# Three head quads of a batch share one accumulator of weighted values, at shifted rows

## The diff under test

Quads 0, 1 and 2 of a batch accumulate together in bank 6 for twelve steps. The values of a head lie in the middle of a longer row of zeros, and a window of 32 columns is taken from it at an offset, so that quad 0 lands in rows 0 to 8, quad 1 in 9 to 17 and quad 2 in 18 to 26 of a head's 32 rows, with zeros added to the others. Quad 3 is alone. Copies, turns and normalisations stand after quads 2, 3, 6 and 7 only; a normalisation is one reciprocal and two multiplications, one for each half of the rows. The weighted values wait for a copy only where an accumulation opens.

```diff
--- before.py
+++ after.py
@@ -43,6 +43,9 @@
 LAST = STEPS + LAG2 + LAGV + 1
 NX = B * NE
 AHEAD = 5
+SHIFT = HD2 + 1
+VAT = 2 * SHIFT
+CLOSES = (2, 3, 6, 7)
 FFN_FROM = STEPS
 EPS = 1e-5
 GATE = 1.702
@@ -117,7 +120,7 @@
         qparts = sb("qparts", [P, SLOTS, T], bf16)
         kst = sb("kst", [P, NPAIR, B * SK], bf16)
         qst = sb("qst", [P, NPAIR, B, S], bf16)
-        vaug = sb("vaug", [P, B * NKT, H2, 32])
+        vaug = sb("vaug", [P, B * NKT, H2 + 1, 32])
         m2 = sb("m2", [P, NT, H2])
         nmr = sb("nmr", [P, 2, 2, 2])
         nmq = sb("nmq", [P, 2, 2, 2, HD2, 2], bf16)
@@ -198,7 +201,7 @@
         gu3_ready, th_ready, u3_ready, bup_ready = sem("gu3_ready"), sem("th_ready"), sem("u3_ready"), sem("bup_ready")
         nmq_ready = sem("nmq_ready")
 
-        m7_full, m7_read = sem("m7_full"), sem("m7_read")
+        m7_full, m7_read, o2_half = sem("m7_full"), sem("m7_read"), sem("o2_half")
         st_ps, p2_ready = sem("st_ps"), sem("p2_ready")
         pv_step, oq_ready = sem("pv_step"), sem("oq_ready")
         lg_ready, ex_ready, cw_ready = sem("lg_ready"), sem("ex_ready"), sem("cw_ready")
@@ -209,7 +212,12 @@
 
         block = ctx.enter_context(nc.Block())
 
-        turned_at = lambda g: (g - LAG2 - LAGV - 4) // 4 if g >= LAG2 + LAGV + 4 and (g - LAG2 - LAGV) % 4 == 0 else None
+        def turned_at(g):
+            u, rest = (g - LAG2 - LAGV - 4) // 4, (g - LAG2 - LAGV) % 4
+            return u if rest == 0 and u in CLOSES else None
+        group = {u: k for k, u in enumerate(CLOSES)}
+        slot = lambda u: u % QUADS % 3
+        opens = lambda u: u % QUADS in (0, 3)
 
 
         X1_STEP = 6
@@ -350,7 +358,7 @@
                 nc.gpsimd.tensor_tensor(rstd[:, 0, 2 * b:2 * b + 2], veps[:, 0, 2 * b:2 * b + 2], mhalf[:, 0:2], ALU.pow).then_inc(rstd_ready, 1)
             pool.wait_ge(vaug_clear, 2)
             pool.wait_ge(xn_ready, NT)
-            nc.gpsimd.memset(vaug[:, :, :, HD2:HD2 + 1], 1.0).then_inc(vaug_ones, 1)
+            nc.gpsimd.memset(vaug[:, :, 0:H2, VAT + HD2:VAT + HD2 + 1], 1.0).then_inc(vaug_ones, 1)
 
             for b in range(B):
                 pool.wait_ge(d_x[b], 16)
@@ -437,7 +445,7 @@
 
                 act.wait_ge(v2_ps, b + 1)
                 act.wait_ge(vaug_ones, 1)
-                nc.scalar.activation(vaug[:, NKT * b:NKT * (b + 1), :, 0:HD2],
+                nc.scalar.activation(vaug[:, NKT * b:NKT * (b + 1), 0:H2, VAT:VAT + HD2],
                                      psb(CV_BANK[b]).rearrange("p (t h d) -> p t h d", t=NKT, d=HD2), ACT.Copy).then_inc(vaug_ready, 1)
 
             def outputs1(b):
@@ -500,9 +508,9 @@
             def out_quad(u):
 
                 act.wait_ge(pv_step, 4 * u + 4)
-                if u >= 2:
-                    act.wait_ge(m7_full, use["outputs", u - 2] + 1)
-                nc.scalar.activation(oq[:, u % 2, :], ps[:, 6, 0:S], ACT.Copy).then_inc(oq_ready, 1)
+                if group[u] >= 2:
+                    act.wait_ge(m7_full, use["outputs", CLOSES[group[u] - 2]] + 1)
+                nc.scalar.activation(oq[:, group[u] % 2, :], ps[:, 6, 0:S], ACT.Copy).then_inc(oq_ready, 1)
 
             def max_rows(u):
 
@@ -542,7 +550,7 @@
                         max_rows(k)
                 if LAG2 <= g < STEPS + LAG2:
                     exponentials(g - LAG2)
-                if g >= LAG2 + LAGV and (g - LAG2 - LAGV) % 4 == 3:
+                if g >= LAG2 + LAGV and (g - LAG2 - LAGV) % 4 == 3 and (g - LAG2 - LAGV) // 4 in CLOSES:
                     out_quad((g - LAG2 - LAGV) // 4)
                 for kind, k in uses_at(g):
                     if kind not in ("maxima", "outputs"):
@@ -749,13 +757,15 @@
             def head_outputs(u):
 
                 b, quad = unit(u)
+                first, n = (0, 3) if slot(u) else (3, 1)
                 dve.wait_ge(m7_full, use["outputs", u] + 1)
                 o = ps[:, M7, 0:S].rearrange("p (i k c) -> p i k c", i=2, c=32)
-                link(nc.vector.reciprocal(rs2[:, 2 * b:2 * b + 2, 4 * quad:4 * quad + 4], o[:, :, :, HD2]))
-                nc.vector.tensor_tensor(o2[:, 2 * b:2 * b + 2, 32 * quad:32 * quad + 32].rearrange("p i (k d) -> p i k d", d=HD2),
-                                        o[:, :, :, 0:HD2],
-                                        rs2[:, 2 * b:2 * b + 2, 4 * quad:4 * quad + 4].unsqueeze(3).to_broadcast([P, 2, 4, HD2]),
-                                        ALU.mult).then_inc(m7_read, 1)
+                r = rs2[:, 2 * b:2 * b + 2, 4 * first:4 * (first + n)].rearrange("p i (q k) -> p i k q", k=4)
+                link(nc.vector.reciprocal(r, o[:, :, :, HD2:SHIFT * n:SHIFT]))
+                for i in range(2):
+                    nc.vector.tensor_tensor(o2[:, 2 * b + i, 32 * first:32 * (first + n)].rearrange("p (q k d) -> p k q d", k=4, d=HD2),
+                                            o[:, i, :, 0:SHIFT * n].rearrange("p k (q c) -> p k q c", c=SHIFT)[:, :, :, 0:HD2],
+                                            r[:, i, :, :].unsqueeze(3).to_broadcast([P, 4, n, HD2]), ALU.mult).then_inc(m7_read if i else o2_half, 1)
 
             def expert_half(n):
 
@@ -1000,9 +1010,10 @@
                     last = [mm(ps[0:4 * HD2, M7, j * P:(j + 1) * P], nmq[:, b % 2, j, :, :, :].rearrange("p s j g -> p (s j g)"), identb,
                                start=True, stop=True) for j in two][-1]
                 if kind == "outputs":
-                    pe.wait_ge(oq_ready, b + 1)
-                    last = [nc.tensor.transpose(at(j), oq[:, b % 2, j * P:(j + 1) * P], identf) for j in two][-1]
+                    pe.wait_ge(oq_ready, group[b] + 1)
+                    last = [nc.tensor.transpose(at(j), oq[:, group[b] % 2, j * P:(j + 1) * P], identf) for j in two][-1]
                 if kind == "o2T":
+                    pe.wait_ge(o2_half, 2 * (b + 1))
                     last = [nc.tensor.transpose(at(j), o2[:, 2 * b + j, :], identf) for j in two][-1]
                 if kind == "y2":
                     last = [mm(at(j), o2T[:, (2 * b + j) * P:(2 * b + j + 1) * P], xcol("wo"), start=True, stop=True) for j in two][-1]
@@ -1084,16 +1095,19 @@
 
             def weighted_values(g):
 
-                b, quad = unit(g // 4)
+                u = g // 4
+                b, quad = unit(u)
                 step = g % 4
-                if step == 0 and g >= 4:
-                    pe.wait_ge(oq_ready, g // 4)
+                if step == 0 and opens(u) and u:
+                    pe.wait_ge(oq_ready, sum(c < u for c in CLOSES))
                 if quad == 0 and step == 0:
                     pe.wait_ge(vaug_ready, b + 1)
                 pe.wait_ge(p2_ready, 2 * g + 2)
+                v = vaug[:, b * NKT + step, :, :].rearrange("p h c -> p (h c)")
                 for k in range(4):
-                    last = mm(ps[32 * k:32 * k + 32, 6, 0:S], vaug[:, b * NKT + step, 4 * quad + k, :], pT2[:, g % RING, k, :],
-                              start=(step == 0), stop=(step == NKT - 1))
+                    at = 32 * (4 * quad + k) + VAT - SHIFT * slot(u)
+                    last = mm(ps[32 * k:32 * k + 32, 6, 0:S], v[:, at:at + 32], pT2[:, g % RING, k, :],
+                              start=(step == 0 and opens(u)), stop=(step == NKT - 1 and u in CLOSES))
                 last.then_inc(pv_step, 1)
 
 
@@ -1122,7 +1136,7 @@
                     pe.wait_ge(d_dn, 32)
                     pe.wait_ge(p2_ready, 2 * STEPS)
                 if m == 2:
-                    pe.wait_ge(oq_ready, UNITS)
+                    pe.wait_ge(oq_ready, len(CLOSES))
                 if m >= 3:
 
                     if (m - 3) % NE == NE - 1:
```

## The computation

```python
def _L0_xattn_ref(q, k, v, Wq, Wk, Wv, Wo):
    N_HEAD = 16
    ...
    qh = qp.reshape(b, lq, N_HEAD, -1).transpose(0, 2, 1, 3)
    kh = kp.reshape(b, lv, N_HEAD, -1).transpose(0, 2, 1, 3)
    vh = vp.reshape(b, lv, N_HEAD, -1).transpose(0, 2, 1, 3)
    d = qh.shape[-1]
    scores = jnp.einsum('bhqd,bhkd->bhqk', qh, kh) / jnp.sqrt(jnp.float32(d))
    p = jax.nn.softmax(scores, axis=-1)
    attn = jnp.einsum('bhqk,bhkd->bhqd', p, vh)
    attn = attn.transpose(0, 2, 1, 3).reshape(b, lq, -1)
    return attn @ Wo.T
...
x = x + _L0_xattn_ref(_layernorm(x, axis=-1), ctx_1024, ctx_1024, ...)
```

## Baseline

| | |
|---|---|
| time, median of 3 | 144.63 us (144.01 to 145.5) |
| profiled execution, its own time | 144.38 us |
| its span | 142.6 us |
| PE (matmul) busy | 126.4 us, 89% |
| DVE (VectorE) busy | 112.9 us, 79% |
| ACT (ScalarE) busy | 81.3 us, 57% |
| POOL (GpSimd) busy | 43.8 us, 31% |
| granted TensorE clock | 9 tenths or more in all 40 slices |
| chain that ended last | PE 57%, DVE 14%, DMA 13%, ACT 7%, issue 5%, POOL 2% |

### Its profile

How to read it: one execution, slowest core, us unless ns; L and a number is a source line. 1 busy time by engine, 2 the same in 40 slices (tenths; PEclk the granted TensorE clock), 3 DMA queues, 4 the chain that set the end, 5 groups by cost and what they waited for, 6 DMA issues and landing times.

```text
span 142.6 us, 3213 instructions
## 1 busy us (share of the span) xinstructions
PE 126.4 (89%) x1143; PEld 76.6 (54%) x1143; DVE 112.9 (79%) x283; ACT 81.3 (57%) x179; POOL 43.8 (31%) x84
## 2 busy tenths in 40 slices
PE   4999888698878998996998999999979999699991
PEld 1356666343223334342453455556768899389991
DVE  6458797879999898996999598564859986997783
ACT  3035713841138897885887689784564763366530
POOL 8351002017230202112021225342444665264540
PEclk9999999999999999999999999999999999999999
DMA  4999607855671034200000000000000000010001
GB/s 124 350 332 367 165 5 106 166 95 80 127 141 36 0 55 67 39 11 1 5 0 12 0 5 0 5 0 0 5 0 0 5 0 0 0 37 5 2 0 37
DMA packets 8255, 8.49 MB, mean 60 GB/s; under 512 B 808, under 2 KB 6320, under 8 KB 8240
## 3 DMA queue, kind: packets, MB, share of 16 engines
q1 hardware_dynamic: 7952, 7.47, 22.7%
q10 hardware_dynamic: 288, 0.82, 1.6%
HBM read 4.75 MB, written 0.26 MB: 35 GB/s over the span
## 4 chain that ended last, share of the span: by engine, by line
PE 57%; DVE 14%; DMA 13%; ACT 7%; issue 5%; POOL 2%; SPq 0%; DVEq 0%; ACTq 0%; POOLq 0%
PE ps L1110 10%; PE ps L1113 9%; PE ps L1095 9%; DMA qst<-nmp 8%; PE ps L1134 8%; PE ps L1052 5%; PE ps L1068 4%; ACT pT L496 3%; DMA xs<-x 3%; DVE xbo L807 2%; DMA qst<-qparts 2%; DVE m L815 2%; PE ps L911 2%; PE ps L933 1%; DVE big L636 1%
## 5 line engine op out<-in xcount | busy, mean ns | idle before, releaser
L815 DVE TENSOR_REDUCE m<-ps 128x2 f32<-128x1024 f32 x32 | 38.0, 1219 | 3.1 <-PE ps L1052 2.9
L496 ACT ACTIVATE pT<-ps 128x512 f32<-128x512 f32 x64 | 34.5, 590 | 9.1 <-PE ps L1068 8.7
L534 ACT ACTIVATE big<-ps,bup 128x256 f32<-128x256 f32 x32 | 15.1, 470 | 13.3 <-PE ps L1113 12.8
L1052 PE MATMUL ps<-kst,qst 64*128 64x512 bf16 x64 | 18.1, 382 | 3.7 <-DMA qst<-nmp 3.1
L1095 PE MATMUL ps<-pT,vaug 128*32 128x256 f32 x256 | 20.4, 391 | 0.0
L1110 PE MATMUL ps<-xnT,wexp 128*128 128x256 f32 x64 | 20.1, 396 | 0.3 <-DVE big L766 0.3
L1068 PE MATMUL ps<-qst,kst 64*128 64x256 bf16 x128 | 18.9, 273 | 0.4 <-ACT pT L496 0.2
L1113 PE MATMUL ps<-xnT,wexp 128*128 128x256 f32 x64 | 19.0, 379 | 0.0
L336 POOL TENSOR_TENSOR big<-big 128x256 f32<-128x256 f32 x19 | 13.9, 732 | 16.1 <-DVE big L769 6.4
L766 DVE TENSOR_SCALAR big<-ps,w 128x256 f32<-128x256 f32 x32 | 15.3, 479 | 3.0 <-PE ps L1110 2.8
L769 DVE TENSOR_SCALAR big<-big 128x256 f32<-128x256 f32 x32 | 11.0, 345 | 8.1 <-ACT big L534 7.9
(11 more groups left out here) (138 smaller groups left out, 163.8 us busy)
## 6 DMA issues: line engine op xcount, KB each, us to landing
wexp<-gu SPq DMA_DIRECT2D x1, 2048.0 KB, 11.4
kst<-kparts SPq DMA_DIRECT2D x16, 128.0 KB, 3.2
qst<-qparts SPq DMA_DIRECT2D x16, 64.0 KB, 2.4
ctx_sb<-ctxT ACTq DMA_DIRECT2D x1, 512.0 KB, 4.8
w<-pack SPq DMA_DIRECT2D x1, 412.0 KB, 5.6
w<-pack ACTq DMA_DIRECT2D x1, 290.0 KB, 3.5
xs<-x SPq DMA_DIRECT2D x2, 128.0 KB, 4.2
out<-xbo SPq DMA_DIRECT2D x2, 128.0 KB, 1.9
```

What stands on the lines that cost most here:

```text
L496: nc.scalar.activation(pT2[:, g % RING, 1 - k:4:2, :], psb(4 + k).rearrange("p (j q) -> p j q", j=2), ACT.Exp, scale=float(HD2) ** -0.5).t ...
L534: nc.scalar.activation(u1[:, n % 2, :], ps[:, 2 + n % 2, 0:S], ACT.Identity, bias=bias_u).then_inc(u1_ready, 1)
L815: nc.vector.tensor_reduce(m2[:, qt, 2 * pair:2 * pair + 2], ps[:, s2_bank(g):s2_bank(g) + 2, :], AX.X, ALU.max, negate=True).then_inc(m2_r ...
L1052: last = mm(psb(s2_bank(g) + s), qst[half, pair, b, qt * P:(qt + 1) * P], kst[half, pair, b * SK:(b + 1) * SK], start=True, stop=True)
```

## A guess before measuring

The chain was taken to run mostly on TensorE, leaving it every fourth step for ScalarE and a transfer. Gains of 0.54 + 0.25 + 0.37 = 1.16 us took 144.63 to 143.47, rounded to 143.4 us, range 142.5 to 144.5.

## Measured

New time over old: 0.9885, so faster.

The changed kernel took 142.12 us (141.19 to 143.03, 13 runs) against 143.91 us before (13 runs): ratio 0.9885, 95% interval 0.9862 to 0.9909. By the ratio that is 1.65 us less of 143.91, with an interval of 1.3 to 2.0 (the medians differ by 1.79); 1.2 us (143.4 against 144.63) were forecast, and the time lies under the forecast range. The 144.63 us of the kernel before was a median of three runs; over 13 runs it is 0.72 us lower. The two profiled executions took 144.38 and 141.98 us; their difference, 2.4 us, is larger than that of the medians, so the traces are read stretch by stretch and against the traces of the experiments.

What follows compares the result with a forecast made beforehand.

Steps and rivals of the forecast that it cites:

- The picture of the chain: Attention steps: waits run mostly on TensorE, leaving every fourth step for ScalarE and a transfer of about 3 us.
- The turn of quad 4 falls in the shadow of its transfer and gives nothing more: Second batch, quad 4: removing its turn gains nothing beyond the 0.27 us for its copy before the maxima copy.
- The copies before a transfer: Copies of quads 0 and 4 right before a maxima copy: 0.27 us each; quad 1, before the next transfer: 0.25.
- The turn of quad 5: Turn in a stretch where TensorE alone is the chain: removing it gains all of its 0.37 us.
- The wider normalisation: Normalisation on VectorE, with a longer reciprocal and two multiplications for one: runs in VectorE's gaps, charged nothing.
- The feared way to a slower end: Transfers set the steps, gains vanish into waits, second multiplication delays about 0.4 us: 145.0 us; slower by over 1%: 0.08.

## Review

### Why the forecast had the way right and the gain too small

**The direction was right.** Fewer copies and turns on a path of TensorE, ScalarE and transfers make the kernel faster: 142.12 us against 143.91, ratio 0.9885 (0.9862 to 0.9909). Forecast were 143.4 us and at least 142.5. Of the 1.28 us between 143.4 and 142.12, 0.72 is the starting point (144.63 was the median of three runs, 143.91 that of 13); the other 0.56 is gain, 1.79 us between the medians where 1.23 was forecast. The picture of the chain was half right: before, it left TensorE for the first, third, fifth and seventh of the eight maxima transfers (37.96, 51.17, 62.78 and 75.57 us), so every eighth step and not every fourth.

**The step that failed: "The turn of quad 4 falls in the shadow of its transfer and gives nothing more".** It was priced at 0.27 us, for the copy alone. With the copy, the turn and the normalisation of that quad put back into the changed kernel, it took 142.66 us against 141.81 on the same chip, 0.85 us more. This is the main cause of the outcome: about half of the 1.65 us, and the largest miss. The turn was in no shadow. Bank 7 takes its uses in a fixed order, and the next use was the turn of the normalised rows for the experts. That one could start only when VectorE had read quad 4, and VectorE had two row maxima and a layer norm to do first; TensorE waited 0.66 us for it, then 0.19 us for the transfer. The turn and normalisation alone put back made the stretch from the maxima turn of step 26 to the router's matmul of step 32 0.76 us longer (10.92 against 10.16), with the 0.66 us of waiting back.

The gain needed a second thing, which the forecast took as fixed: the length of the transfer. It was 3.19 us before and 2.1 in the changed kernel. Without the copy, the copy of the maxima came only 0.28 us earlier behind its turn (0.75 us before, 0.47 after). With 3.19 us from its issue at 74.04 the transfer would have landed at 77.23 and held the key scores, which began at 76.45, by some 0.8 us. That is an estimate from these rows; it leaves about 0.3 us of gain, nearly the forecast term. In the four traces with the copy of quad 4 in place this transfer took 2.8 to 3.2 us, in the four without it 2.1 to 2.3. So the way through VectorE is shown by experiment; why the transfer grew shorter is not, beyond its going together with an instruction packet (last section).

**Why it was missed.** The chain of waits shows at each step only the wait that ended last. There it was the transfer, and the wait for VectorE, which ended in the same step and 0.6 us earlier (its turn started at 78.19, the key scores at 78.81), was printed in the timeline but not in the chain. Either way alone held the step: the stretch took 10.92 us with the turn back, 11.21 with the copy back (its transfer long again), 10.92 to 11.17 with both, 10.16 with neither. Such ways do not add: with one of them off, the stretch was at most 0.25 us shorter than with both; the change took off both. The Trainium skill's page "DMA: Bandwidth & Descriptors" says, under "Rules for kernel authors", to issue a transfer early, compute, and wait late, so that its fixed cost overlaps; here the overlapping steps had a wait of their own, 0.66 us, which ended only 0.6 us before the transfer's.

**The copies before a transfer.** For quads 0 and 1, 0.27 and 0.25 us were forecast. With only the first batch shared, the time between the first and fifth maxima transfer fell from 24.82 to 24.07 us; in the other kernels that share it, it was 23.8 to 24.2. That is 0.6 to 1.0 us; that kernel as a whole took 0.6 to 1.3 us less. The two terms came out at about their size: 0.24 us for the copy of quad 0, read from the first to the third transfer's issue (13.21 us before, 12.97 in the changed kernel), and for quad 1 0.21 us for the copy (from the landing of the third transfer to the issue of the fourth, 3.38 to 3.17) and 0.06 for the turn (from the fourth issue to the fifth, 5.42 to 5.36). The rest is the length of the third transfer, 2.3 to 2.7 us where quads 0 to 2 share and 2.8 where not, which the forecast took as fixed too; why it changed is not settled, as other transfers run beside it.

**The turn of quad 5** was priced at its full 0.37 us, since TensorE alone is the chain there. It gave 0.17: the turn fell away, but the expert matmuls behind it took 0.63 us instead of 0.43. Their weight load had begun under the turn (84.45 in the kernel before, the matmuls at 84.56) and now begins with the matmuls (both at 82.01).

**The wider normalisation** cost nothing that shows in the sum: eight multiplications of 219 ns on average (four over 96 columns at 252, four over 32 at 185) in place of eight of 225. TensorE waited 0.20 us for one of them, at 100.20. The feared way to a slower end did not happen.

The sum, from the stretches: 0.7 us (quads 0 and 1), 0.76 to 1.01 (quad 4; 11.17 to 10.16 between the kernel before and the changed one) and 0.17 (quad 5), so 1.6 to 1.9 us, against 1.65 measured (1.3 to 2.0).

### What to carry to other kernels

Before a piece of work is called hidden behind a transfer, list every wait that ends in that step, not the last only: a shared buffer with a fixed order makes the next use wait for the reader of the one taken away. Price a change that removes two parallel ways by what is left, not by adding its parts. Do not take a transfer's length from one trace as fixed: this one was 3.19 us in one kernel and 2.1 in the other, and by the estimate above most of the gain of quad 4 hung on that. When the whole time is too noisy for half a microsecond, the length of one stretch, between two instructions present in every kernel, tells the variants apart.

### What the runs showed of the hardware

The same 16 KB transfer of maxima took from 1.7 to 3.3 us. For the last four of them, where no other data transfer runs, the length goes with the packets of instruction queue q8. In all eight traces the fifth had one of them 0.7 to 0.9 us behind its issue and took 2.8 to 3.3 us; the sixth and eighth had none and took 1.7 to 1.8. The seventh had one 0.6 to 0.8 us behind its issue in the kernel before, in the one with only the first batch shared and in both with the copy put back, and took 2.8 to 3.2 us; in the other four that packet began 0.2 to 0.95 us ahead of the issue, and the transfer took 2.1 to 2.3. In all eight traces the seventh had a packet of q14 behind its issue as well. The third, with other data beside it, took 2.3 to 2.4 us where q8's packet began 0.4 us ahead of its issue, 2.6 to 2.7 where it came 0.2 to 0.3 us behind, and 2.8 where it came 0.8 behind. In each of the twelve long ones among the last four transfers, the last three of the 48 packets started 0.2 to 0.7 us behind the rest.

The Trainium skill's page "DMA: Bandwidth & Descriptors" ("Why a DMA increments its semaphore by 16 and not by 1") has each of the engines that carry a transfer count its own end, so that only the full count means landed; the late packets agree with a transfer that waits for its slowest engine. The Trainium skill's page "Runtime: NRT & Kernel Launch" ("Instruction fetch mechanics") has instructions refilled in blocks of 16 KiB over a DMA queue of the sequencer, a cost it calls mostly hidden. The traces agree on the blocks for q8 (9 packets, 0.15 MB), while those of q14 were half as large (6 packets, 0.05 MB). But the transfers with a q8 packet behind their issue were 1.0 to 1.6 us longer than the sixth and eighth, which had none. That the fetch is the cause is a correlation over these traces; no run moved a fetch alone.
